# A batch pipeline for the first stage, with DMA swaps of queries and keys issued by ScalarE

**Profile.** One profiled execution on the slowest core, in us unless ns is written; L12 is line 12 of the kernel. 1 busy time (PEld: TensorE's weight loads), 2 busy tenths in 40 slices (PEclk: granted clock), 3 DMA queues, 4 the chain that ended last, 5 costly groups with the idle time before them and its releaser, 6 DMA issues.

```text
span 1373.9 us, 30170 instructions
## 1 busy us (share of the span) xinstructions
PE 1050.7 (76%) x8852; PEld 642.9 (47%) x8853; DVE 894.1 (65%) x1888; ACT 392.3 (29%) x826; POOL 699.7 (51%) x706
## 2 busy tenths in 40 slices
PE   1786878768688587686866778778999996877776
PEld 1254354454454445434435555445666664444342
DVE  6784966858658677596685344434555552999996
ACT  2333424334243333342322211111222221322231
POOL 3163452543715526246152599999700003788886
PEclk9997979979789798797977799989999998999998
DMA  7321234114322233123325899999999997899996
GB/s 258 115 100 66 96 130 126 65 76 122 130 71 83 113 122 120 55 84 137 92 96 222 174 240 260 219 206 250 223 232 223 222 231 265 300 317 313 311 305 221
DMA packets 286718, 240.17 MB, mean 175 GB/s; under 512 B 197296, under 2 KB 217520, under 8 KB 286544
## 3 DMA queue, kind: packets, MB, share of 16 engines
q1 hardware_dynamic: 241856, 122.91, 33.6%
q0 software_dynamic: 24080, 78.92, 17.7%
q10 hardware_dynamic: 20736, 37.76, 9.6%
HBM read 100.86 MB, written 100.93 MB: 147 GB/s over the span
## 4 chain that ended last, share of the span: by engine, by line
PE 29%; DVE 19%; issue 18%; POOL 16%; SPq 8%; DMA 5%; ACT 3%; DVEq 1%; POOLq 0%; ACTq 0%
PE bank L470 20%; POOL stage L800 7%; SPq L593 6%; POOL expert_rows L711 5%; DVE qsin L1212 5%; DMA xTc<-expert_rows 4%; DVE qswap L1209 3%; PE bank L1755 3%; DVE probs L1317 2%; POOL res L811 2%; SPq L590 2%; PE bank L1735 1%; PE bank L1748 1%; DVE qkT L1218 1%; PE bank L1726 1%
## 5 line engine op out<-in xcount | busy, mean ns | idle before, releaser
L470 PE MATMUL bank<-we,xTc 128*128 (+1 forms) x2112 | 280.0, 285 | 59.1 <-DMA xTc<-expert_rows 32.7
L470 PEld LDWEIGHTS bank<-we,xTc 128*128 128x128 f16 x2112 | 202.1, 101 | 166.2 <-issue 126.8
L800 POOL DMA_INDIRECT stage<-expert_outputs,idx x128 | 137.4, 1073 | 195.7 <-DVE idx L1528 161.2
L702 POOL TENSOR_TENSOR qcos<-qs,tab 128x512 f32<-128x512 f32 x64 | 84.1, 1318 | 259.6 <-ACT qs L870 148.8
L1495 DVE SCALAR_TENSOR_TENSOR hf<-bank,csc,sg 128x128 f32<-128x128 f32 x176 | 61.3, 349 | 224.2 <-ACT sg L1006 224.2
L1006 ACT ACTIVATE sg<-bank,inv_x 128x128 f32<-128x128 f32 x176 | 64.7, 368 | 451.1 <-PE bank L470 451.1
L711 POOL DMA_INDIRECT expert_rows<-x,slots x128 | 124.3, 971 | 71.8 <-issue 38.0
L470 PE MATMUL bank<-we,h 128*128 (+1 forms) x528 | 147.2, 389 | 0.1
L470 PE MATMUL bank<-w_o,oT_d 128*128 128x512 f16 x384 | 93.7, 396 | 48.0 <-DVE prod L1551 29.2
L1755 PE MATMUL bank<-probs,v_sb 128*32 128x128 f32 x1024 | 50.0, 357 | 80.1 <-DVE probs L1317 80.1
L1537 DVE SCALAR_TENSOR_TENSOR acc<-stage,w_all,acc 128x512 f32<-128x512 f32 x128 | 103.2, 806 | 11.1 <-DVE acc L1537 2.5
(11 more groups left out here) (183 smaller groups left out, 1734.1 us busy)
## 6 DMA issues: line engine op xcount, KB each, us to landing
expert_outputs<-y_sb ACTq DMA_DIRECT2D x144, 256.0 KB, 2.6
x_t<-in_x_dram SPq DMA_DIRECT2D x32, 256.0 KB, 5.9
row_columns<-xT SPq DMA_DIRECT2D x32, 256.0 KB, 3.6
normed_attention<-oT SPq DMA_DIRECT2D x32, 256.0 KB, 2.0
xTc<-row_columns SPq DMA_DIRECT2D x32, 256.0 KB, 4.6
oT_d<-normed_attention SPq DMA_DIRECT2D x32, 256.0 KB, 4.2
x_d<-in_x_dram SPq DMA_DIRECT2D x32, 256.0 KB, 5.0
out_dram<-res SPq DMA_DIRECT2D x32, 256.0 KB, 4.0
```

The source lines that it names most:

```text
L470: last = eng.matmul(dst, lhsT, rhs, start=(n == 0), stop=(n == len(pairs) - 1))
L702: pool.tensor_tensor(qcos[:, u % 2, :], qs[:, u % 2, :], T("cos"), ALU.mult).then_inc(S("cos_done"), 1)
L800: pool.indirect_dma_start(out=ygat[:, k, n, :], out_offset=None, in_=yg, in_offset=bass.IndirectOffsetOnAxis(ap=idx[:, k, n:n + 1], axis=0 ...
```

**Timings so far.**

- runs: 1374.13, 1376.82, 1378.38 us; median 1376.82
- profiled execution: 1375.65 us, of which 1373.9 are its span
- TensorE, VectorE, GpSimd, ScalarE busy, share of the span: 76%, 65%, 51%, 29%
- mean granted clock of TensorE: 0.89
- one turn of the first stage: 88.7 us

**Task.**

```python
xn = _layernorm(x, axis=-1)
q = _lrpe_rotate(silu(xn @ Wq))   # per head: x1*cos - x2*sin, x1*sin + x2*cos; x1, x2 the two halves of 32
k = _lrpe_rotate(silu(xn @ Wk))
v, gate = xn @ Wv, xn @ Wg1 @ Wg2
scores = (q_i . k_j) * D                       # chunks of 128 rows, with decay D
o = scores @ v + (q * decay_q) @ S             # S: state carried from chunk to chunk
S = lam * S + (k * decay_k)^T @ v
o = rmsnorm_per_head(o * sigmoid(gate)) * weight
s = o @ Wo
logits = xn @ gate_w.T                         # top 4 of 16, rows go to their experts
return x + s * silu(experts(xn) + shared(xn))
```

**Change tried.** One turn of a loop now works on four batches at once: the normalization of the outputs of batch b - 1, the four chunks of batch b, the projections, rotation and routing of batch b + 1, and the normalization and transposition of batch b + 2. Each of the four steps of a turn holds one chunk, two blocks of queries or keys (2c and 2c + 1) and one block of values. The loop's body holds two turns and runs three times; a turn with parts left out goes before it, two follow, and the outputs of the last batch are normalized behind those. `x16`, `xT` and `qkT` get a second buffer by batch.

The columns of `Wq` and `Wk` are put in another order by the host, so that the two partners of a rotation lie in neighbouring partitions. The swap is two DMAs within SBUF per block, even partitions to odd ones and the other way, issued by ScalarE behind its Silu (`swap`); `rotate` waits for them, and the shuffle goes. The normalization is two activations on ScalarE per tile, with the shift from GpSimd. The transposes of `x` leave TensorE: SP stores the fp16 rows to DRAM (`store_x`) and reads them back with a transposing DMA (`turn_x`). The sums of squares of a batch's four chunks are collected, and one root and one reciprocal serve all four. The scatters are dealt in groups of four. SP's loads of the first two experts and its 16 stores of zero rows come behind the last batch's output stores. The halves of `wo` are made in the buffer of `probs`, stored to DRAM, and read back at the start of the third stage, whose products wait for them.

The diff, cut to its core:

```diff
-SWAP = [(i + HD // 2) % HD for i in range(HD)]
+PAIRED = [i // 2 + (HD // 2) * (i % 2) for i in range(HD)]
...
+    order = []
     for c in range(TPB):
         if c < TPB - 1:
             order += [("kt", c)]
...
+            order += [("rt", 0)]
+        order += [("qk", 2 * c), ("rb", c)]
...
         if c:
             order += [("ms", c - 1)]
         order += [("o", c)]
...
         if c < TPB - 1:
             order += [("kv", c)]
...
+        order += [("qk", 2 * c + 1)]
+        if c == TPB - 1:
+            order += [("ms", c)] + [("gate", g) for g in range(NG)]
+        order += [("v", c)]
+    return order + [("small", 0)]
...
-        x16 = sb("x16", [P, TPB, 2 * DM], F16, a)
-        xT = sb("xT", [P, 2, DC, SEQ], F16, a)
...
+        x16 = sb("x16", [P, 2, TPB, 2 * DM], F16, a)
+        xT = sb("xT", [P, 2, 2, DC, SEQ], F16, a)
...
-        qs = sb("qs", [P, 2, SEQ], F32, a)
-        qswap = sb("qswap", [P, SEQ], F32, a)
-        qsin = sb("qsin", [P, SEQ], F32, a)
+        qs = stage[:, 0:2, 2 * DM:3 * DM]
+        qswap = sb("qswap", [P, 2, SEQ], F32, a)
...
-        qkT = sb("qkT", [P, 2 * NG, SEQ], F32, a)
...
+        qkT = sb("qkT", [P, 2, 2 * NG, SEQ], F32, a)
...
+        w16["o"] = probs[:, :, :].rearrange("p h n -> p (h n)").bitcast(F16).rearrange("p (a c n) -> p a c n", a=2, c=DC)
...
+                apart(sp)
+                sp.dma_start(row_d[bass.ds(r[0] * SEQ + (r[1] * SEQ + j * P), P), :],
+                             x16[:, r[1] % 2, j, :]).then_inc(S(f"row_out{j}"), 16)
...
+            def turn_x(r, j):
+                if j == 0:
+                    filled(sp, r, "v", TPB - 1, row=-2)
+                    apart(sp)
+                    wait(sp, "xT_out", r, -16 * TPB)
+                    apart(sp)
+                wait(sp, f"row_out{j}", r, 16)
+                apart(sp)
+                sp.dma_start_transpose(
+                    xT[:, r[1] % 2, :, :, j * P:(j + 1) * P].rearrange("p a c n -> p (a c) n"),
+                    row_d[bass.ds(r[0] * SEQ + (r[1] * SEQ + j * P), P), :]).then_inc(S("xT_ready"), 16)
...
+                if third:
                     for j in range(TPB):
-                        load_x(following, j)
-                else:
-                    wait(sp, "raw_max", row, 3)
-                    load_expert(0)
-                    load_expert(1)
-
-                    sp.wait_ge(counts_ready, 1)
-                    for e in range(E):
-                        n = sp.value_load(count_i[0:1, e:e + 1], min_val=0, max_val=NTOK)
-                        sp.dma_start(xg[bass.ds(n + e * REG, P), :], zeros[:, :]).then_inc(zero_rows, 16)
+                        load_x(after, j)
+                if own:
+                    load_raw(row)
                 for c in range(TPB):
-                    if c == TPB - 1 and not last:
+                    if c == 2 and third:
+                        store_x(after, 2)
+                        store_x(after, 3)
                         for j in range(TPB):
-                            store_columns(following, j)
-                    store_o(row, c)
...
+                    if own:
+                        store_o(prev, c)
...
+            turn_of_a(0, -1, own=False)
+            with sp.Fori(0, NB // 2 - 1) as g:
+                turn_of_a(g * 2, 0)
+                turn_of_a(g * 2, 1)
+            turn_of_a(NB - 2, 0, third=False)
+            turn_of_a(NB - 2, 1, nxt=False, third=False)
+            for c in range(TPB):
+                store_o((NB - 1, 0), c)
+            wait(sp, "raw_max", (NB - 1, 0), 3)
+            load_expert(0)
+            load_expert(1)
+
+            sp.wait_ge(counts_ready, 1)
+            for e in range(E):
+                n = sp.value_load(count_i[0:1, e:e + 1], min_val=0, max_val=NTOK)
+                sp.dma_start(xg[bass.ds(n + e * REG, P), :], zeros[:, :]).then_inc(zero_rows, 16)
...
+            sp.dma_start(w16_o[:, :, :, :].rearrange("p a c n -> p (a c n)"), wo_d).then_inc(wo_in, 16)
...
+            def turn_of_a(base, par, own=True, nxt=True, third=True):
+                row, following, after = ((base, par + d) for d in range(3))
...
+                    if c == 1 and third:
+                        rsqrt_var(after, 0)
+                        rsqrt_var(after, 1)
+                    if own and c < TPB - 1:
+                        decay_q(row, c + 1)
+                    if nxt:
+                        cosines(following, 2 * c)
+                        if c == TPB - 1:
+                            scatter(following, 1)
+                    if c == 1 and third:
+                        low(after, 0)
+                        low(after, 1)
+                        rsqrt_var(after, 2)
+                        rsqrt_var(after, 3)
+                    if nxt:
+                        cosines(following, 2 * c + 1)
+                    if c == 1 and third:
+                        low(after, 2)
+                        low(after, 3)
+                    if c == 2 and nxt:
+                        scatter(following, 0)
+                    if c == 3 and nxt:
+                        scatter(following, 2)
+                        scatter(following, 3)
+
+            turn_of_a(0, -1, own=False)
+            with pool.Fori(0, NB // 2 - 1) as g:
+                turn_of_a(g * 2, 0)
+                turn_of_a(g * 2, 1)
+            turn_of_a(NB - 2, 0, third=False)
+            turn_of_a(NB - 2, 1, nxt=False, third=False)
...
+            def normalize(r, j):
+                wait(act, "shift_ready", r, j + 1)
...
+
+            def swap(r, u):
+                wait(act, "qs_ready", r, u + 1)
+                apart(act)
+                wait(act, "qk_ready", r, u - 1)
+                apart(act)
+                for a_ in range(2):
+                    act.dma_start(qswap[a_:P:2, u % 2, :], qs[1 - a_:P:2, u % 2, :]).then_inc(S(f"swap_in{u % 2}"), 16)
...
+            def turn_of_a(base, par, own=True, nxt=True, third=True):
+                prev, row, following, after = ((base, par + d) for d in (-1, 0, 1, 2))
+                for c in range(TPB):
+                    if own:
+                        widen(prev, c)
+                    if c == 1 and third:
+                        normalize(after, 0)
+                        normalize(after, 1)
+                    if nxt:
+                        silu_qk(following, 2 * c)
+                        swap(following, 2 * c)
+                    if c == 0 and nxt:
+                        exponents(following)
+                    if c == 1 and nxt:
+                        rank_read(following)
+                    if c and own:
+                        sums_read(row, c - 1)
+                    if c == 1 and third:
+                        normalize(after, 2)
+                        normalize(after, 3)
+                    if own:
+                        high_o(prev, c)
+                        squares(row, c)
+                    if nxt:
+                        silu_qk(following, 2 * c + 1)
+                        swap(following, 2 * c + 1)
+                    if c == 1 and nxt:
+                        gate_high(following)
+                    if c == TPB - 1:
+                        if own:
+                            sums_read(row, c)
+                            roots(row)
+                        if nxt:
+                            for g in range(NG):
+                                gates(following, g)
+                        if third:
+                            gate_read(after)
+                    if nxt:
+                        values(following, c)
+
+            turn_of_a(0, -1, own=False)
+            with act.Fori(0, NB // 2 - 1) as g2:
+                turn_of_a(g2 * 2, 0)
+                turn_of_a(g2 * 2, 1)
+            turn_of_a(NB - 2, 0, third=False)
+            turn_of_a(NB - 2, 1, nxt=False, third=False)
+            for c in range(TPB):
+                widen((NB - 1, 0), c)
+                high_o((NB - 1, 0), c)
...
-                def rotate(u):
-                    wait(dve, "qs_ready", row, u + 1)
-                    apart(dve)
-                    dve.stream_shuffle(qswap[:, :], qs[:, u % 2, :], SWAP).then_inc(S("swap_done"), 1)
-                    wait(dve, "swap_done", row, u + 1)
...
+            def rotate(r, u):
+                p = r[1] % 2
+                wait(dve, f"swap_in{u % 2}", r, 32 * (u // 2 + 1))
+                apart(dve)
+                dve.tensor_tensor(qswap[:, u % 2, :], qswap[:, u % 2, :], T("sin"), ALU.mult).then_inc(S("sin_done"), 1)
...
+                    filled(dve, r, "o", TPB - 1, row=-2)
+                dve.tensor_tensor(qkT[:, p, u, :], qcos[:, u % 2, :], qswap[:, u % 2, :],
+                                  ALU.add).then_inc(S("qk_ready"), 1)
...
+                    if c == 0:
+                        if own:
+                            rotate(row, 2 * NG - 1)
+                    elif nxt:
+                        rotate(following, 2 * c - 1)
+                    if own:
```

(47 more changed lines are left out.)

966 lines of the change are left out of this document (415 added, 551 removed).

**Effect.** Faster: a run takes 5.2% less time than it did.

The changed kernel takes 1295.12 us (median of four runs, 1294.05 to 1309.15); beside it the kernel before took 1375.47. The ratio is 0.948, 95% interval 0.940 to 0.955. The profiled execution took 1294.05 us, its span is 1292.3. In the table further down the medians are of all runs, and the ratios leave out executions more than 1.5% above the fastest of their kernel; two of g1_shuffle's four are of that kind, its profiled one too, so its turns are not given.

What follows compares the result with a forecast made beforehand. Stage one was taken as bound by its order of work, the expert stage by transfers. Fill 97, seven turns 469, last turn 35.5, drain 18.7, tail 31.6, code 8 put the barrier at 660, before 757; time 1283 us, range 1238 to 1385.

Steps and rivals of the forecast that it cites:

- drain: End of stage one: normalizing the last batch's outputs with nothing beside it, through the last low half, 18.7 us.
- SP's tail: Last low half to barrier: expert loads and sixteen zero-row stores lose their cover, 31.6 us, bounds 24 to 32.
- T = 67 us: One pipelined turn of stage one: VectorE's work of 53.2 us plus 14 of its waits.
- the neighbour that I kept: VectorE's rotation: GpSimd working beside it keeps sine and sum at 1137 and 1023 ns; at 0.7 us, work would be 48.
- Code: Stage one's longer written code: instruction fetches add 8 us, between 0 and 20, priced from one GpSimd loop start.
- The fill: Start of stage one: splits end at 54 us, an extra turn takes 42 (35 to 50), first decayed keys at 97.
- The final stage: Its start: output weights (1 MB) are read back with TensorE waiting, 3.5 us, 0 to 5.
- the other reading (T = 70): ScalarE's table loads: a switch also costs a drain, 2.66 us in all; time some 1302 us; chance 1 in 20.
- The clock: Rival in stage one: TensorE's clock stays at 0.85 and bounds the turn at 75 us; 1339 us, chance 0.19.
- The pipeline closes better: Rival in stage one: VectorE's waits shrink and sines speed up, turn 60 us; 1234 us, chance 0.12.
- Late swaps: Rival at odd blocks: swaps landing at 7 us hold up VectorE, turn 84.6 us; 1406 us, chance 0.15.
- No overlap: Rival in stage one: a bank or buffer wait ties batches together, turn stays 88.7 us; 1435 us, chance 0.04.

Runs made afterwards that it cites:

- g1_shuffle: Changed kernel with loop written out, SP's tail beside compute and 16-bit units, its swaps returned to VectorE's shuffles: 1250.5 us, 0.905 of the kernel before.
- e2_tail: Changed kernel with TensorE's assertions on unit numbers, plus zero-row stores and expert loads put back into the last turns: 1300.7 us, 0.947 of the kernel before.

**Why the prediction came out right, and which terms did not.**

The forecast was 1283 us with a range of 1238 to 1385; 1295 came. The mechanism held, and the errors partly cancelled: the barrier came 24.6 us late, and 12.3 of that were made good behind it, 11 of them by luck: the expert stage, which the change leaves alone, was that much shorter, within its spread. The terms:

| term | forecast | measured |
|---|---|---|
| first decayed keys | 97 | 104.0 |
| seven turns and code | 469 + 8 | 509.2 |
| last turn to last gated output | 35.5 | 29.1 |
| drain | 18.7 | 18.7 |
| SP's tail | 31.6 | 23.6 |
| barrier | 660 | 684.6 |
| from there to the end of the span | 620 | 607.7 |

*The turn.* VectorE's work was put at 53.2 and is 52.1; its waits at 14 and are 16.4 in the first turn, the swaps 4.9 (forecast 4), the high half 4.9 (3), keys and scores at the start 3.4 (2.5). Written out, the turn is 68.7 and 69.5: T = 67 was right to 2.5 us. One price inside was wrong: the sine fell from 1137 ns to 696, since the neighbour that I kept did mostly vanish: in the trace before, 55 of the 64 sines ran for more than half their time beside a tensor operation of GpSimd (1206 ns on average, the other nine 692), in the trace after 12 of 64 (1125 ns, the others 690). That makes 3.5 us a turn, made up by other rows.

*Code: the term that was too small.* "I add 8 us for such fetches, between 0 and 20." Each kernel against its own base it is 27 in the seven turns of one pair (508.3 - 481.0) and 18 in the other (504.7 - 486.3), and 23 by the medians of the first: near the upper bound or beyond it. The step took one start of GpSimd as the price of all fetches; what costs is each jump back in a body that the engines don't keep, on each engine, once VectorE and TensorE stand on the path. Two jumps with 5.5 on VectorE and 4.2 to 4.8 on TensorE are 20; the rest, where the pair gives 27, lies in the turns around them, at a granted clock of 0.83 to 0.88.

*The fill.* The splits end at 50.4, not 54; the extra turn then takes 53.6, beyond its bounds of 35 to 50. ScalarE's normalization ahead of block 2 is part of it: behind the block, the first keys come at 100.1, against 105.2 in the base of that run.

*Last turn, drain and tail.* The last turn took 6.4 us less than forecast; no run shows why. The drain is right to a tenth. The tail lies where it was put; each zero store takes 1.1 us (17.26/16) and not 1.47 (23.46/16). In the old place other engines were at work beside them, but that alone is not the reason: in e2_tail they run beside compute again, in groups of four that take 5.48, 4.00, 4.16 and 3.91 us, 1.1 each. The cause stays open.

*The final stage.* Its first product starts 5.9 us after the stage's first load (1064.64 to 1070.51), where 3.0 passed before (1149.03 to 1151.98): 2.9 more, against 3.5. In both kernels the row names the load of row columns as what released it, not the output weights: these stand ahead of the columns in SP's queue but are not what ends that wait.

*The table load.* Between block 7 and the gates ScalarE loads a table at 237.60 for 1.28 us and the root follows at 238.89, as in the earlier trace rows; no drain shows, and the other reading (T = 70) has nothing in the rows.

*The rivals.* The clock: 0.92 and 0.91 over the seven turns of the two written-out kernels, 0.89 in the changed one, where the kernel before had 0.85; so it rises, in the changed kernel less than the 0.9 that was named as a sign. The pipeline closes better: not as written, but moving the normalization gives 64.9. Late swaps: not at a median of 3.6 us; reached when each is sent twice. But their sign, VectorE waiting longest for the swaps, nearly showed (36.1 us against 41.7 for the high halves), and it does show in both written-out kernels (41.2 and 47.1 us, the longest); the turn stays near T all the same. No overlap: fell, batches do overlap.

**What to carry to other kernels.**

In the pipeline over batches a stall of VectorE or TensorE showed in the time, so the loop body that was doubled for the sake of two buffers had to pay for its jump. Look for instruction packets in every turn, and behind the jump for an engine that idles with "issue" as its releaser; where both appear, write the loop out and measure. When work moves into another engine's queue, look at what stands behind the first wait: here the normalization ahead of a block cost 32 us. And ask what in a change makes the gain: here the new transport and its issuer were neutral, and what is left is the order with the work that moved along with it.

**What the hardware showed that was not expected.**

- At the jump back of a body of two turns VectorE idled 5.5 us and TensorE 4.2 to 4.8; with the same turns fetched in a straight line neither idled with nothing to wait for.
- With an assertion per loaded register on TensorE's queue the expert stage took 406 to 419 us in four kernels, and without it 373 to 390 in ten, at a DMA share of 1.0.
- Beside a tensor operation of GpSimd VectorE's sine took 1206 ns on average, without one 692 (55 and 9 of the 64 sines before).
- An issue of a swap on ScalarE's queue took 0.47 to 2.0 us (median 0.57), where the stores of the earlier trace rows took 0.34.
- The expert stage, unchanged, took 373 to 390 us in ten profiled executions; a difference of 11 us there says nothing about an edit elsewhere.
